# The start of an attention and feed-forward kernel reordered: x loaded first, sixteen projection units ahead of the lead, the rest in pairs

## What was changed

- The first x tile is asked for ahead of the weights of the projection, and ScalarE's first transfers wait for it. The far four x tiles (512 KB each), before all asked for after the fourth unit's store, are asked for one by one after the near v units' stores.
- Sixteen units run ahead of the lead. Their order changes: after the eight qk units of a half, v units and the other qk units alternate. The lead's 32 units run in pairs, sixteen pairs spread evenly over its blocks. v has three slots for what it stores (before two), and its copy is two instructions.
- The rows of ones of `Ks` come from VectorE: four copies of 128x4096 from `Vs`, which holds ones, cover the whole of `Ks`, and the transfers of constants into `Ks` are two instead of eight (into `Qs` two instead of four), each row contiguous. SyncE waits for the four copies ahead of these transfers.
- The last tile's end is done in two halves, each with its own sum, norm and store.

```diff
-UNIT_EVERY = 4
-UNITS_FIRST = 8
+UNITS_FIRST = 16
 PART_SLOTS = 6
-CONST_DMAS = 3 + 2 * 2 + 2 * 2 * 2
+V_SLOTS = 3
+CONST_DMAS = 3 + 2 + 2
+VARIES = 2
+TWO = 2
...
-    units = [("qk", t, m) for t in near for m in (0, 2)] + [("v", t, half) for t in near for half in range(2)] + [
-        ("qk", t, m) for t in far for m in (0, 2)] + [("v", t, half) for t in far for half in range(2)] + [
-        ("qk", t, m) for t in range(NT) for m in (1, 3)]
+    units = []
+    for tiles in (near, far):
+        units += [("qk", t, m) for t in tiles for m in (0, 2)]
+        units += [unit for t in tiles for half in range(2) for unit in (("v", t, half), ("qk", t, 1 + 2 * half))]
...
-    unit_after = {UNIT_EVERY * (i - UNITS_FIRST + 1) - 1: i for i in range(UNITS_FIRST, UNITS)}
-    units_last = [i for r, i in unit_after.items() if r >= len(ring_at[0][0])]
+    pair_ends = [r for r in ring_at[0][0] if ring[r][0] == "unit" and ring[r][1][4] == 1]
+    TURNS = (UNITS - UNITS_FIRST) // TWO
+    units_after = {pair_ends[(j + 1) * len(pair_ends) // TURNS - 1]: range(UNITS_FIRST + TWO * j, UNITS_FIRST + TWO * j + TWO)
+                   for j in range(TURNS)}
...
-            rows = dram["alibi_k_rows"].rearrange("r (n t) -> r n t", t=TB)
             for at in (0, HALF):
-                for slot in range(2):
-                    queue.dma_start(Ks[at:at + ALIBI, p, :, slot].bitcast(F32), rows).then_inc(loaded, DMA)
-                    queue.dma_start(Ks[at + QK_ROWS:at + ROWS, p, :, slot].bitcast(F32), rows[2:4]).then_inc(loaded, DMA)
+                queue.dma_start(Ks[at:at + VARIES, p].bitcast(F32).rearrange("p n s t -> p (n s t)"), dram["alibi_k_rows"]
+                                ).then_inc(loaded, DMA)
 
...
+            sp.dma_start(x_at[0], x_src[0]).then_inc(x_loaded[0], DMA)
             for k in range(KC):
                 sp.dma_start(w_qkv[k], dram["w_attn"][k * P:(k + 1) * P]).then_inc(w_loaded, DMA)
-            sp.dma_start(x_at[0], x_src[0]).then_inc(x_loaded[0], DMA)
             sp.dma_start(b_qk, dram["b_qk"]).then_inc(bias_loaded, DMA)
             sp.dma_start(b_v, dram["b_v"]).then_inc(bias_loaded, DMA)
             for t in near[1:]:
                 sp.dma_start(x_at[t], x_src[t]).then_inc(x_loaded[t], DMA)
...
             sp.wait_ge(alibi_k_copied, DMA)
+            sp.wait_ge(k_ones_ready, 4)
             load_k_constants(sp, 0, shared.const_loaded)
             sp.wait_ge(alibi_q_copied, DMA)
-            near_alibi = dram["alibi_q_rows"].rearrange("(g s h) r (n t) -> g h s r n t", s=2, h=2, t=TB)
             for half in range(2):
-                for slot in range(2):
-                    sp.dma_start(Qs[HALF * half:HALF * half + ALIBI, :, slot].bitcast(F32), near_alibi[0, half, slot]
-                                 ).then_inc(shared.const_loaded, DMA)
+                sp.dma_start(Qs[HALF * half:HALF * half + ALIBI].bitcast(F32).rearrange("p n s t -> p (n s t)"),
+                             dram["alibi_q_rows"][half]).then_inc(shared.const_loaded, DMA)
 
...
-                if (kind, t, which) == ("qk", 1, 2):
-                    for later in far:
-                        sp.dma_start(x_at[later], x_src[later]).then_inc(x_loaded[later], DMA)
+                if kind == "v" and which == 1 and t in near:
+                    sp.dma_start(x_at[far[t]], x_src[far[t]]).then_inc(x_loaded[far[t]], DMA)
...
-                        if r in unit_after:
-                            unit(unit_after[r])
-                    for i in units_last:
-                        unit(i)
+                        for i in units_after.get(r, ()):
+                            unit(i)
...
+            act.wait_ge(x_loaded[0], DMA)
...
-                    if p >= 2:
-                        act.wait_ge(v_stored[p % 2], DMA * (p // 2))
-                    nc.scalar.activation(v_sb[p % 2][:, :, :, 0], psum[:, RINGS + i % SLOTS].rearrange("p (s h d) -> p s h d", s=2, d=D),
-                                         ACT.Copy).then_inc(unit_read, 1)
+                    if p >= V_SLOTS:
+                        act.wait_ge(v_stored[p % V_SLOTS], 2 * DMA * (p // V_SLOTS))
+                    for s in range(2):
+                        copy = nc.scalar.activation(v_sb[p % V_SLOTS][s][:, :, 0], psum[:, RINGS + i % SLOTS, s * C:(s + 1) * C].rearrange(
+                            "p (h d) -> p h d", d=D), ACT.Copy)
+                    copy.then_inc(unit_read, 1)
 
...
+            dve.wait_ge(v_ones_ready, 2 * V_SLOTS + 1)
+            for p in range(2):
+                for n in range(0, NT, NT // 2):
+                    nc.vector.tensor_copy(Ks[:, p, n:n + NT // 2].rearrange("p n s t -> p (n s t)"),
+                                          Vs.rearrange("p n h x -> p (n h x)")).then_inc(k_ones_ready, 1)
 
...
+                if i == number["v", 0, 0]:
+                    pool.wait_ge(v_ones_ready, 2 * V_SLOTS + 1)
+                    pool.wait_ge(k_ones_ready, 4)
...
+            def last_halves(t, n):
+
+                dve.wait_ge(kept_ready, t + 1)
+                dve.wait_ge(out_stored, DMA * t + 1)
+                for b in range(BANKS):
+                    half = slice(2 * b, 2 * b + 2)
+                    dve.wait_ge(down_ready, BANKS * t + b + 1)
+                    nc.vector.tensor_mul(z[:, half], row_psum[:, b], s5[:]).then_inc(z2_ready, 1)
+                    dve.wait_ge(z2_ready, BANKS * t + b + 2)
+                    nc.vector.tensor_add(z[:, half], z[:, half], x1_kept[:, half]).then_inc(kept_used, 1)
+                    dve.wait_ge(kept_used, t + b + 2)
+                    for s in range(2 * b, 2 * b + 2):
+                        nc.vector.bn_stats(stats[:, s], z[:, s]).then_inc(stat_step, 1)
+                    dve.wait_ge(stat_step, 2 * SUB * n + 4 * b + 2)
+                    for s in range(2 * b, 2 * b + 2):
+                        nc.vector.bn_aggr(moments[:, s], stats[:, s]).then_inc(stat_step, 1)
+                    dve.wait_ge(stat_step, 2 * SUB * n + 4 * b + 4)
+                    nc.vector.tensor_scalar_add(var_eps[:, half], moments[:, half, 1], EPS).then_inc(var_ready, 1)
+                    dve.wait_ge(rstd_ready, n + 2 + b)
+                    for s in range(2 * b, 2 * b + 2):
+                        nc.vector.tensor_scalar(out_sb[:, s], z[:, s], moments[:, s, 0:1], rstd[:, s:s + 1],
+                                                ALU.subtract, ALU.mult).then_inc(out_ready, 1)
+
...
-            second_sum(NT - 1, 2 * NT - 1)
-            normalise_out(NT - 1, 2 * NT - 1)
+            last_halves(NT - 1, 2 * NT - 1)
```

More of the change, by code:

```diff
@@ L153, in attention @@
     UNITS = len(units)
-    unit_after = {UNIT_EVERY * (i - UNITS_FIRST + 1) - 1: i for i in range(UNITS_FIRST, UNITS)}
-    units_last = [i for r, i in unit_after.items() if r >= len(ring_at[0][0])]
+    pair_ends = [r for r in ring_at[0][0] if ring[r][0] == "unit" and ring[r][1][4] == 1]
+    TURNS = (UNITS - UNITS_FIRST) // TWO
+    units_after = {pair_ends[(j + 1) * len(pair_ends) // TURNS - 1]: range(UNITS_FIRST + TWO * j, UNITS_FIRST + TWO * j + TWO)
+                   for j in range(TURNS)}
+    assert len(units_after) == TURNS and TWO * TURNS == UNITS - UNITS_FIRST
     with ExitStack() as ctx:
@@ L177, in attention @@
         w_stage = sb("w_stage", [P, 2, F], F32)
-        v_more = sb("v_more", [P, 2 * TB], F32)
+        v_more = sb("v_more", [P, 2, TB], F32)
         x_at = [probs[:, 2 * t:2 * t + 2] for t in range(PSLOTS // 2)] + [
@@ L185, in attention @@
         b_v, b_qk, b_qk_scaled = shared.w_proj[:, 0], shared.scales[:, 0, 0:4], shared.scales[:, 1, 0:4]
-        v_homes = [acc[:].rearrange("p b t -> p (b t)"), v_more[:]]
-        v_sb = [home.rearrange("p (s h x d) -> p s h x d", s=2, x=2, d=D) for home in v_homes]
+        v_homes = [[home[:, half] for half in range(2)] for home in (acc, v_more)] + [
+            [shared.b_proj[:].rearrange("p a c -> p (a c)"), shared.s5[:].rearrange("p a c -> p (a c)")]]
+        v_sb = [[home.rearrange("p (h x d) -> p h x d", x=2, d=D) for home in homes] for homes in v_homes]
         parts = [shared.w_early[:, b].rearrange("p (c t) -> p c t", t=TB) for b in range(PART_SLOTS)]
@@ L199, in attention @@
         v_ones_ready = sem("v_ones_ready")
+        k_ones_ready = sem("k_ones_ready")
         x_loaded = [sem(f"x_loaded_{t}") for t in range(NT)]
@@ L204, in attention @@
         parts_stored = [sem(f"parts_stored_{b}") for b in range(PART_SLOTS)]
-        v_stored = [sem("v_stored_0"), sem("v_stored_1")]
+        v_stored = [sem(f"v_stored_{b}") for b in range(V_SLOTS)]
         q_loaded = [sem(f"q_loaded_{c}") for c in range(NT)]
@@ L239, in load_q @@
                 if g:
-                    src = dram["alibi_q_rows"].rearrange("(g s h) r (n t) -> g h n r s t", s=2, h=2, t=TB)
-                    queue.dma_start(Qs[at:at + ALIBI, c].bitcast(F32), src[g, half, c]).then_inc(q_loaded[c], DMA)
```

(70 more changed lines are left out.)

## The computation

```python
qkv = x @ W_attn + b_attn
att = q @ k.T / sqrt(16) + alibi * slope + causal
y = softmax(att) @ v @ W_proj + b_proj
x = layernorm(x + y)
h = silu(lin(x, w1)) * lin(x, w2)
h = gelu(lin(h, h1)); h = gelu(lin(h, h2))
out = layernorm(x + lin(h, w3))
```

## Baseline

| what | value |
|---|---|
| time, median of 3 runs | 2324.53 us (2319.7 to 2325.49) |
| the profiled execution's own time | 2324.27 us |
| its span in the profile | 2322.5 us |
| PE busy | 2248.2 us (97%) |
| DVE busy | 1702.7 us (73%) |
| ACT busy | 1450.5 us (62%) |
| POOL busy | 227.1 us (10%) |

### Profiler output for the unedited kernel

How to read it: one execution, slowest core, us unless ns; L and a number is a source line. 1 busy time by engine, 2 the same in 40 slices (tenths; PEclk the granted TensorE clock), 3 DMA queues, 4 the chain that set the end, 5 groups by cost and what they waited for, 6 DMA issues and landing times. The chain is left out here.

```text
span 2322.5 us, 36647 instructions
## 1 busy us (share of the span) xinstructions
PE 2248.2 (97%) x13794; PEld 1253.7 (54%) x13794; DVE 1702.7 (73%) x2841; ACT 1450.5 (62%) x2833; POOL 227.1 (10%) x381
## 2 busy tenths in 40 slices
PE   5999999999999999999999999997999999999998
PEld 3544444444444444444444444433888888888886
DVE  2878999997899998999998899963543643643632
ACT  2247888777788786788877788885443443443442
POOL 2541000101100001010011100010000000000000
PEclk8998999998999998999998999998999999999999
DMA  7753000008100012000013100033000100100000
GB/s 232 212 190 94 13 13 13 19 29 254 39 20 20 10 42 57 27 26 20 15 46 126 60 6 6 6 96 111 30 10 27 36 9 27 36 9 27 9 10 10
DMA packets 73330, 118.55 MB, mean 51 GB/s; under 512 B 11520, under 2 KB 36864, under 8 KB 72976
## 3 DMA queue, kind: packets, MB, share of 16 engines
q1 hardware_dynamic: 63696, 103.20, 14.2%
q10 hardware_dynamic: 7440, 12.85, 1.8%
q0 software_dynamic: 2048, 0.56, 0.1%
HBM read 80.37 MB, written 48.30 MB: 55 GB/s over the span
## 5 line engine op out<-in xcount | busy, mean ns | idle before, releaser
L592 DVE TENSOR_REDUCE chunk_max<-psum 128x1 f32<-128x512 f32 (+3 forms) x2176 | 1313.7, 668 | 184.0 <-PE psum L412 96.1
L564 ACT ACTIVATE probs<-psum 128x512 f32<-128x512 f32 (+3 forms) x2304 | 1114.9, 597 | 304.4 <-PE psum L434 298.4
L434 PE MATMUL psum<-Qs,Ks 54*128 54x512 f32 (+3 forms) x2304 | 829.4, 451 | 3.7 <-ACT w_early L530 1.4
L409 PE MATMUL psum<-Ks,Qs 52*128 52x512 f32 (+3 forms) x2304 | 755.4, 425 | 21.8 <-DMA Ks<-parts_dram 20.1
L434 PEld LDWEIGHTS psum<-Qs,Ks 54*128 54x128 f32 x2304 | 381.5, 190 | 589.3 <-ACT probs L564 545.4
L454 PE MATMUL y_psum<-probs,Vs 128*32 128x512 f32 (+3 forms) x4608 | 591.0, 586 | 12.0 <-POOL probs L648 10.2
L409 PEld LDWEIGHTS psum<-Ks,Qs 52*128 52x128 f32 x2304 | 377.3, 190 | 88.8 <-DVE chunk_max L592 48.8
L908 PE MATMUL hid_psum<-hid_hi,Ks 128*128 128x512 f32 x1024 | 406.5, 397 | 0.0
L908 PE MATMUL hid_psum<-hid_lo,Ks 128*128 128x512 f32 x1024 | 404.5, 395 | 0.0
L1068 DVE TENSOR_TENSOR hid_lo<-full_f,hid_hi 128x512 fp32r<-128x512 f32 x192 | 134.8, 702 | 270.9 <-ACT hid_hi L988 269.8
L986 ACT ACTIVATE full_f<-hid_psum,scales 128x512 f32<-128x512 f32 x128 | 88.2, 689 | 311.6 <-PE hid_psum L908 287.1
(11 more groups left out here) (83 smaller groups left out, 1105.6 us busy)
## 6 DMA issues: line engine op xcount, KB each, us to landing
parts_dram<-w_early SPq DMA_DIRECT2D x32, 512.0 KB, 3.2
Ks<-parts_dram SPq DMA_DIRECT2D x192, 64.0 KB, 2.7
Qs<-parts_dram SPq DMA_DIRECT2D x144, 64.0 KB
yT_dram<-acc ACTq DMA_DIRECT2D x32, 256.0 KB, 2.6
Ks<-ffn_w_copy_dram SPq DMA_DIRECT2D x16, 512.0 KB, 11.8
Vs<-v_ones_dram SPq DMA_DIRECT2D x24, 256.0 KB, 2.9
yT<-yT_dram SPq DMA_DIRECT2D x32, 128.0 KB
sums<-yT_dram SPq DMA_DIRECT2D x32, 128.0 KB
```

What stands on the lines that cost most here:

```text
L409: mm = nc.tensor.matmul(psum[:, r % RINGS, at:at + w], Qs[rows, tb, slot, u * P:(u + 1) * P], Ks[rows, g % 2, c, slot, 0:w], start=True, s ...
L434: nc.tensor.matmul(psum[:, bank[e], 0:TB - skip], Ks[rows, g % 2, s // SUB, slot, (s % SUB) * P:(s % SUB + 1) * P], Qs[rows, tb, slot, ski ...
L564: nc.scalar.activation(probs[:, e % PSLOTS, 0:TB - skip], psum[:, bank[e], 0:TB - skip], ACT.Exp).then_inc(exp_done, 1)
L592: nc.vector.reduce_max(chunk_max[:, tb, half, slots[0]:slots[-1] + 1, u, c], psum[:, r % RINGS].rearrange("p (s k) -> p s k", s=len(slots) ...
```

## Measured

The kernel now needs 1.7% more time.

The changed kernel took 2359.22 us (median of 4 runs, 2357.99 to 2362.98), the kernel before 2322.11 us (median of 4, 2314.38 to 2325.49). The ratio is 1.0169, with a 95% interval of 1.0136 to 1.0201: 37 us slower. The profiled run took 2358.36 us, with a span of 2356.6 us.

The account below looks back on a forecast made before the run. The prediction took the way through DRAM to bound TensorE at the start and VectorE's 96 us to be the lead's floor. Start +1 and lead -9 gave -8 us, so 2316.5 us, range 2304 to 2330.

Parts of the forecast that it names:

- The lead is bound by VectorE where TensorE keeps up: Lead: VectorE's 96 us is the floor, busy 96.05 of 121.00 us before; with 32 units TensorE has slack.
- the forecast of 112: Lead: becomes 112 us, 9 less than the 121.00 us before.
- A pair costs 0.9 us of VectorE, 14 us in all, and the last pair 2 us: Lead: a 3.4 us pair drains four banks of 0.68 us, losing 0.9 us in each of sixteen; 2 at the last.
- The copies end at 17 to 24 us and the first stores slip to then: Start: four copies, each half to all of a 3.47 us memset, hold SyncE's queue; stores, before near 16 us, wait.
- the lead starts at 41 to 48 us: Start: first block at 41 to 48 us, on average 45, 1 us later than before.
- The far x tiles delay the rows in the kernel before: Start, kernel before: 2 MB of far x, asked for first, probably delay Ks rows while TensorE idles 20.14 us.
- The end gains nothing: Last tile: VectorE must finish the first half before the second; some 7 us from last sum to store's issue stay.
- The slower end that the prediction named, 2332 us: Copies at memset pace or below, TensorE at half clock, lead 15 us later, pairs leave VectorE idle; slower: chance 0.16.

## Afterwards

### Why the prediction was wrong

The main cause is the pairing of the projection units in the lead. With that one number changed, one unit for every 4.75 blocks instead of two for every 9.5, the changed kernel took 2315.3 us, the same as the kernel before on the same chip (2318.4); with pairs it takes 2359.2, against 2322.1. The other way round, the old kernel's units put in pairs made its lead 153.2 us instead of 117.1.

The prediction said 2316.5 us, 1 us lost at the start and 9 gained in the lead. Step by step:

**The lead is bound by VectorE where TensorE keeps up: right.** The maxima took 92 to 95 us with or without pairs, and where units ran one by one the 32 units had the slack that the prediction saw: a lead of 110.5 us, 6.6 less than before. But the 121 us that the forecast of 112 was compared with ran 4 us past the lead's end, at 160.8 us: the lead before was 117.1 us, so a lead of 112 would have gained 5 us, not 9.

**A pair costs 0.9 us of VectorE, 14 us in all, and the last pair 2 us: the step that failed.** The gaps of the changed lead are 54.5 us in 15, 3.6 us each, and after the last pair VectorE had nothing for 6.2 us until the first score. Two things were mis-sized.

- What the ring holds. I set a pair of 3.4 us against four banks of 0.68 us, which is 0.7 us rather than the 0.9 that I wrote. The maxima come every 0.61 us, and the pair takes 3.64 us from its first matmul to the next block at full clock. TensorE also waits for free banks just before the pair, so that VectorE has only 1.91 us of work left, and the next block takes another 0.53 us to make. With the clock at full speed the gap was 3.64 - 1.91 + 0.53 = 2.26 us.
- The clock. I priced the pair at the full clock; the half clock stood only in the sentence on a slower end, and there as a result of a starved start. Between the pairs TensorE makes ten blocks for 6 us of VectorE's work, and from the fifth on it waits for VectorE to free a bank, 0.4 us at each block and 1.0 us at the first. There the granted clock read 1.00 (2.4 GHz), and in the 3.43 us that followed, the first part of the pair, 0.53, nearly all at 1.2 GHz. Such a pair takes 5.33 us and its gap is 3.95. The Trainium skill (TensorE: Matmul & The Clock Gate, A second HAM failure mode: psum-queue depth-cycling) describes a kernel in which short idle times between groups of matmuls, as PSUM banks cycle, make the clock swing between its two levels; this trace agrees, with 1.00 and 0.53 in turn.

Of the 44 us between the leads with pairs and with single units some 21 are the clock, as an estimate: ten of the fifteen pairs took 18 us more together than at 3.64 us each, and the last pair 7.9 us to the first score, against 5.1 in the old kernel with its units in pairs, where the clock read 1.00. The other 23 are the drained ring. No kernel isolated that split: a float32 matmul after each block, whose result nobody read, held 1.00 in all sixteen pairs, two bf16 matmuls in thirteen, and a pair then took 3.64 us. But a block took TensorE 0.95 and 0.76 us, longer than VectorE's 0.61, and both lost more than they gave back.

Units one by one escape both. From a unit's first matmul to the next block it is 1.91 us, about what the ring has left for VectorE, so that VectorE's gaps around 90 us were 0.35 and 0.55 us, and 13.7 us in the whole lead, and the clock stayed at 1.00.

**The copies end at 17 to 24 us and the first stores slip to then: right; the lead starts at 41 to 48 us: too early.** The copies ended at 18.6 us and the first stores went out at 19.95, but the lead started at 51.5. What I left out is how long the stores take behind the new constants, and that sixteen units can't run on, with three PSUM slots, while ScalarE waits for the first store. That one landed after 13.1 us, no sooner than the 12.4 of the kernel before, although the far x tiles were out of its way. TensorE stood still from the ninth unit to 37.2 us, and the seven units that were left took until the lead's start. With the constants loaded as before, the first store landed after 10.0 us, TensorE resumed at 32.8 us and the lead started at 48.0. In the changed kernel's trace the DMA engines' share was 0.2 from 26.5 to 33 us, about three of 16 at work on average, while everything waited. The Trainium skill (DMA: Bandwidth & Descriptors, Why a DMA increments its semaphore by 16 and not by 1) says that a transfer is spread over the largest number of engines, up to 16, that divides the outer sizes of both sides; by that rule a transfer into two partitions, as into Ks here, uses two, and one into four, as into Qs, four. The share fits that, but no run here shows single engines.

**The far x tiles delay the rows in the kernel before: not tested alone.** With them moved and the constants loaded as before, the first store landed after 10.0 us instead of 12.4, which fits a delay of some 2 us, but the order of the first loads had changed too. It didn't bring the lead forward: with them moved and units one by one, the first block was 6.7 us later.

**The end gains nothing: off by 1.5 us.** The second half does wait for the first, but its shorter sum and store more than pay for that: 11.0 us from the last sum's first product to the end, against 12.5.

**The slower end that the prediction named, 2332 us, had the wrong cause.** It needed copies at a memset's pace, 3.47 us, or slower. They took 9.98 us for four. TensorE did stand still at the start and its clock fell to 0.50 there, but the lead began 7.8 us later, not 15, and the rest of the loss came from the pairs. The Trainium skill (VectorE: DVE Perf Modes, Mode 2×_2P — use both read ports for one tensor) says that a copy within SBUF can use both read ports and make two results a cycle. Here a copy took 2.5 us where a memset of the same size took 3.47, a ratio of 1.4; no run shows how many results a cycle that was.

### What to carry to other kernels

Where one engine feeds another through a ring of n buffers and also has side work, cut the side work so that one piece takes no longer than what is left in the ring takes to drain: against 1.91 us left, a piece of 1.91 us cost 0.35 to 0.55 here, one of 3.64 cost 2.26 and one of 5.33 cost 3.95. Take what is left from a trace, not from the number of buffers: four banks of 0.61 us would have been 2.4. Price a burst of TensorE work also at the lower clock where it follows a stretch held back by another engine. Moving work ahead gained nothing here, where the same in-order engines then waited for the first store: look at what lands first, not at how much idle time there is.

### What was not expected of the hardware

The clock fell although TensorE never stood still for long: between pairs its waits were 0.4 us each and 1.0 us once, the profile shows it busy for 3.64 of 4.69 us, and the clock read 0.53 right after. In the old kernel with pairs every eight blocks the same pattern fell at some pairs and not at others (0.68 in one, 1.00 in the next). Nor were such waits needed: with two bf16 matmuls after each block the clock fell to 0.50 in the midst of a stretch of blocks, 5.05 us in which the profile shows TensorE busy throughout. What exactly brings the fall stays open.

Beside the four copies on VectorE, which ended at 18.6 us, GpSimd's first two subtractions took 2.7 and 3.3 us. The third began at 19.7 us and took 1.26. With the constants loaded from DRAM and no copies, all five subtractions of that stretch took 1.27 us each.
